# Turning the first group's row maxima for two heads at a time, and taking its units pair by pair

## The chip, the cores and the metric

One Trainium2 chip with eight cores. All eight run the same program on their own rows of the input, and no data passes between them during the run. The metric is the device time of one execution in microseconds, that of the slowest core, as the median over runs. Engines are called PE (TensorE), DVE (VectorE), ACT (ScalarE), POOL (GpSimd) and SP (SyncE, which here only issues DMAs).

## The reference

The input x is 2 x 1024 x 128 in float32. A half-weighted mixture of experts, then attention, then the half-weighted mixture again:

```
x = x + 0.5 * ffn(layernorm(x))          # 16 experts of width 64, top 2, and a shared one
x = x + attn(layernorm(x))
x = x + 0.5 * ffn(layernorm(x))

attn: 16 heads of 8 columns
  scores = q @ k.T / sqrt(8) + slope[head] * min(key - query, 0)
  y      = softmax(scores) @ v
  return y @ W_proj + b_proj
```

## The kernel before

Each core owns 256 queries (OWN, two blocks of 128) of one of the two batches and computes the first mixture and the keys and values for all 1024 positions of that batch, in two slabs of 512. Heads are taken in NG = 4 groups of GH = 4 heads. LAST = 8 groups are worked off: G = 0 to 3 against the first slab of keys (p = 0), G = 4 to 7 against the second (p = 1). A softmax needs the row maximum, and the exponential is of scores with keys in the partitions, so each group goes through two products:

- **Tiles.** tile(b) on PE (L1285) is a 128 x 512 product with queries in the partitions, for one head and one block of queries. DVE takes its maximum over the keys, in the first slab with the decay table added (L976, a custom operation and a read of its accumulator), in the second alone (L969). Eight tiles (SLABS_TILES) make a group; they go round three PSUM banks, so tile b waits for DVE's tile b - 3.
- **Turning the maxima.** POOL splits the eight maxima in two parts and writes them into spare columns of q_blocks (split_maxima, L547 and L549). PE turns the two 128 x 128 blocks (turn_maxima, L1297) into half a bank, ACT copies them to q_turned (maxima, L747), and POOL casts that, one head after the other, into q_heads (heads_less_top, L525). The maxima thereby become extra rows of the product, and scores come out less their maxima.
- **Units.** A unit u is one pair of heads (pair = u % 2) against one tile of 128 keys (w = u // 2). scores(u) on PE (L1320 in the diagonal blocks, L1324 elsewhere) fills a bank, exp(u) on ACT (L754) writes probs, a group has UNITS = 8. For the first two key tiles of a group in the first slab POOL multiplies probs of all four heads with decay_exp (own_tile, L556), which waits for both pairs' exps of that key tile. pv(w) on PE (L1344) sums probs @ v of all four heads for one key tile.

The order on each engine is written out by hand, and each engine works its own list strictly in that order; semaphores link them. On PE, tiles run ahead of the units: after scores(u), PE issues tiles up to min(u + LEAD + 1, 11 + 5 * u // 4), with LEAD = 14. The next group's turn_maxima stands at unit 7 of group 0, unit 6 of group 1 and unit 3 of later groups (TURN_AT, TURN_LATER).

Around group 0 other work is interleaved. ACT makes the heads of groups 2 and 3 out of PSUM (later_heads, L731), copies v, loads the table of Exp with a tiny activation (L804), and between exp(3) and exp(7) normalises the second slab's four tiles (normalise, L670). That needs minus_mean_rstd, which POOL makes in a chain of four small operations (inverse_deviation and minus_mean, L487 to L497) from moments that DVE takes after tile 7. PE turns the normalised tiles at unit 7 and makes the second slab's keys at unit 8. PE also issues matmuls that compute nothing (keep_clock, L1187), to keep itself busy through waits.

These lines set PE's order in the unit loop:

```
for k in range(UNITS):
    u = G * UNITS + k
    if k > 0:
        scores(u)
    ahead = min(u + LEAD + 1, 11 + 5 * u // 4, LAST * SLABS_TILES)
    for b in range(done, ahead):
        tile(b)
    done = max(done, ahead)
    if k == 0:
        scores(u)
```

## Time and profile before

| | us |
|---|---|
| median of 3 runs | 168.15 (167.55 to 168.59) |
| the profiled execution | 167.59 |
| its span on the slowest core, core 6 | 165.5 |
| spans of the eight cores | 163.8 to 165.5 |
| busy in the span: PE | 143.0 (86%) |
| DVE | 104.8 (63%) |
| ACT | 89.4 (54%) |
| POOL | 91.5 (55%) |

Times in the trace count from the start of the span. The rest of an execution's time, 2.1 us, lies around the span. A row of a timeline is an instruction, or several of a kind merged, with its start, its duration and, in brackets, how long its engine had been idle before it and who released it. The ends of matmuls are modelled, so the start of PE's rows says more than their length. The first slab's attention (groups 0 to 3) runs from about 67 to 103, the second slab's to about 141, then the projection and the second mixture follow.

### The profile page before, as it was taken

The numbers are of one execution on the slowest core, as the hardware profiler recorded it, in microseconds if no ns is written. First come the engines' busy times: TensorE is split into PE (matmuls) and PEld (weight loads), VectorE is DVE, ScalarE is ACT, GpSimd is POOL, SyncE is SP. The second block draws the span as 40 slices with busy tenths as digits, with TensorE's granted clock in tenths as the row PEclk, the third lists the DMA queues.
The fourth block names the chain that finished last, engine by engine and source line by source line (L and its number), as shares of the span: only waits on it lengthen the run. The fifth ranks groups of instructions, "written<-read, shape, count | busy, mean of one in ns | idle before, by whom it ended". The sixth has DMA issues, their size and how long they took to land.

```text
span 165.5 us, 2734 instructions; the slowest of 8 cores (163.8 to 165.5 us)
## 1 busy us (share of the span) xinstructions
PE 143.0 (86%) x851; PEld 92.3 (56%) x851; DVE 104.8 (63%) x290; ACT 89.4 (54%) x187; POOL 91.5 (55%) x151
## 2 busy tenths in 40 slices
PE   3967979899999999997989869698989697888981
PEld 1325856576776668655456536354644343658870
DVE  4187868996559466698756757666768111338861
ACT  4035636156564755766955455556666676404740
POOL 8464599389999559528745676733241500020860
PEclk9999999999999999999999999999999999999999
DMA  4899920000000025621203030000000000000001
GB/s 123 218 278 312 306 67 2 4 0 2 0 2 0 4 63 127 152 73 30 63 5 95 0 95 0 0 4 2 0 4 0 0 2 4 0 0 0 4 0 32
DMA packets 6413, 8.57 MB, mean 52 GB/s; under 512 B 800, under 2 KB 4320, under 8 KB 6272
## 3 DMA queue, kind: packets, MB, share of 16 engines
q1 hardware_dynamic: 6400, 8.41, 18.5%
q8 instruction: 7, 0.11, 0.3%
q14 instruction: 6, 0.05, 0.1%
HBM read 5.92 MB, written 0.13 MB: 37 GB/s over the span
## 4 chain that ended last, share of the span: by engine, by line
PE 61%; DVE 11%; ACT 10%; POOL 7%; DMA 4%; issue 4%; SPq 1%; POOLq 1%; DVEq 0%; ACTq 0%
PE psum L1112 15%; PE psum L1344 10%; PE psum L1168 8%; PE psum L1285 6%; PE psum L1324 5%; DMA x<-in_x_dram 4%; ACT probs L754 4%; PE psum L1152 3%; DVE top L969 3%; PE psum L1187 2%; PE psum L1356 2%; PE psum L1297 2%; POOL probs L556 2%; PE psum L1087 1%; DVE x_n L864 1%
## 5 line engine op out<-in xcount | busy, mean ns | idle before, releaser
L754 ACT ACTIVATE probs<-psum 128x512 f32<-128x512 f32 x64 | 35.1, 604 | 18.8 <-PE psum L1324 12.4
L421 POOL TENSOR_TENSOR hidden_low<-hidden,hidden_high 128x512 fp32r<-128x512 f32 (+3 forms) x25 | 28.3, 1135 | 15.8 <-ACT hidden_high L700 15.6
L969 DVE TENSOR_REDUCE top<-psum 128x1 f32<-128x512 f32 x32 | 20.7, 684 | 10.1 <-PE psum L1285 10.1
L1285 PE MATMUL psum<-k_rows,q_heads 128*128 128x512 f32 x64 | 25.7, 415 | 0.0
L976 DVE CUSTOM_DVE_ANT_0 silu<-psum,decay 128x512 f32<-128x512 f32 x32 | 20.3, 685 | 6.4 <-PE psum L1285 6.4
L700 ACT ACTIVATE hidden_high<-hidden 128x512 fp32r<-128x512 f32 (+3 forms) x27 | 15.0, 557 | 13.1 <-DVE hidden L923 13.1
L923 DVE TENSOR_TENSOR hidden<-gated,psum 128x512 f32<-128x512 f32 (+1 forms) x24 | 14.2, 597 | 9.4 <-PE psum L1152 8.7
L1112 PE MATMUL psum<-xT_high,w_gate_up_high 128*128 128x512 f32 (+1 forms) x51 | 19.7, 386 | 0.5 <-DVE gated L906 0.5
L1324 PE MATMUL psum<-q_heads,k_rows 128*128 128x512 f32 x48 | 19.6, 439 | 0.5 <-ACT probs L754 0.3
L525 POOL CAST q_heads<-q_turned 32x256 fp32r<-32x256 f32 x36 | 14.1, 393 | 8.0 <-ACT q_turned L747 6.3
L1112 PE MATMUL psum<-xT_low,w_gate_up_high 128*128 128x512 f32 (+1 forms) x51 | 18.2, 358 | 0.0
L1112 PE MATMUL psum<-xT_high,w_gate_up_low 128*128 128x512 f32 (+1 forms) x51 | 18.2, 357 | 0.0
L1344 PE MATMUL psum<-probs,v 128*32 128x256 f32 x256 | 16.9, 385 | 0.0
L906 DVE TENSOR_TENSOR gated<-silu,psum 128x512 f32<-128x512 f32 (+1 forms) x24 | 14.1, 593 | 2.5 <-ACT silu L693 1.6
L693 ACT ACTIVATE silu<-psum 128x512 f32<-128x512 f32 (+3 forms) x27 | 13.9, 514 | 2.8 <-PE psum L1112 2.8
L1285 PEld LDWEIGHTS psum<-k_rows,q_heads 128*128 128x128 f32 x64 | 11.9, 188 | 5.6 <-issue 2.8
L556 POOL TENSOR_TENSOR probs<-probs,decay_exp 128x512 f32<-128x512 f32 x8 | 10.2, 1277 | 5.6 <-ACT probs L754 5.6
L1324 PEld LDWEIGHTS psum<-q_heads,k_rows 128*128 128x128 f32 x48 | 8.8, 188 | 6.9 <-ACT probs L754 3.9
L1168 PE MATMUL psum<-hidden_high,w_down_high 128*128 128x512 f32 (+3 forms) x27 | 12.3, 457 | 0.0
L1112 PEld LDWEIGHTS psum<-xT_high,w_gate_up_high 128*128 128x128 f32 x51 | 9.7, 190 | 2.9 <-DVE gated L906 1.0
L1192 PE MATMUL psum<-wT 128*128 128x512 bf16 x28 | 9.1, 487 | 2.6 <-DVE wT L1005 2.6
L1344 PEld LDWEIGHTS psum<-probs,v 128*32 128x32 f32 x256 | 6.8, 109 | 6.7 <-issue 2.2
(136 smaller groups left out, 256.4 us busy)
## 6 DMA issues: line engine op xcount, KB each, us to landing
decay_exp<-in_decay_exp_dram SPq DMA_DIRECT2D x1, 1024.0 KB, 12.5
decay<-in_decay_dram SPq DMA_DIRECT2D x4, 256.0 KB, 3.9
raw_rows<-keys_high SPq DMA_DIRECT2D x8, 128.0 KB, 2.6
probs<-in_gate_up_dram SPq DMA_DIRECT2D x1, 640.0 KB, 8.2
x<-in_x_dram SPq DMA_DIRECT2D x2, 256.0 KB, 4.7
probs<-in_down_dram SPq DMA_DIRECT2D x1, 512.0 KB, 6.5
q_all<-in_q_all_dram SPq DMA_DIRECT2D x1, 512.0 KB, 9.6
raw_rows<-keys_low SPq DMA_DIRECT2D x4, 128.0 KB, 2.6
```

Of the source, the lines that this page charges most:

```text
L421: eng.tensor_tensor(hid_parts[1][n % RING][rows, 0:F.width], hid[n % HID][rows, 0:F.width], hid_parts[0][n % RING][rows, 0:F.width].bitcas ...
L525: pool.tensor_copy(q_heads[rows, g, j], q_turned[rows, g]).then_inc(done, 1)
L700: act.activation(hid_parts[0][n % RING][rows, 0:F.width], hid[n % HID][rows, 0:F.width], ACT.Copy).then_inc(F.high_s, 1)
L754: act.activation(probs[:, w % SLOTS, 2 * pair:2 * pair + 2], score_of(u).rearrange("p (j t) -> p j t", j=2), ACT.Exp).then_inc(exp_s, 1)
L923: dve.tensor_tensor(to, gated[e % 2][:, 0:F.width], weights_of(F, e), ALU.mult).then_inc(F.hid_s, 1)
L969: dve.tensor_reduce(top[:, b:b + 1], tile_of(b), AX_X, ALU.max).then_inc(tile_free_s, 1)
L976: dve.tensor_tensor_reduce(junk[:, b % 2], tile_of(b), table, 1.0, -3.0e38, ALU.add, ALU.max, top[:, b:b + 1]).then_inc(tile_free_s, 1)
L1112: ins = pe.matmul(out, w_gu[a][:, at:at + P], xT[b][:, F.cols[s]], start=(k == 0), stop=(k == 2))
L1168: ins = pe.matmul(out_ps[:, 0:F.width], w_dn[a][rows, at:at + C], hid_parts[b][n % RING][rows, 0:F.width], start=(c == 0 and k == 0), stop ...
L1285: pe.matmul(tile_of(b), q_heads[:, g, j, i * P:(i + 1) * P], k_rows[:, g, at:at + SLAB], start=True, stop=True).then_inc(tile_s, 1)
L1324: ins = pe.matmul(score_of(u), k_rows[:, g, at:at + P], q_heads[:, g, heads].rearrange("p j t -> p (j t)"), start=True, stop=True)
L1344: ins = pe.matmul(acc_ps[j * JW:(j + 1) * JW], v_tiles[:, p * TPS + s, at:at + JW], probs[:, w % SLOTS, j], start=(s == 0), stop=(s == TPS ...
```

## The change

Group 0's maxima are split, turned, copied and cast in two halves of two heads, each with its own semaphores: the first half after tile 3, the second after tile 7. Group 0's units run over all four key tiles of heads 0 and 1 first (u = 0 to 3), then over those of heads 2 and 3 (u = 4 to 7). exps_of(w), the count of exps that own_tile and pv wait for, becomes 5 + w in group 0. Bank 5 takes the place of bank 3 for the first units, since bank 3 still holds the later groups' heads. The head copies of groups 2 and 3 on ACT are spread between the first exps, and the table load moves ahead. PE issues nine tiles instead of eleven before the loop, the bound 11 + 5 * u // 4 becomes 9 + 5 * u // 4, and eight keep_clock matmuls go.

The diff, cut to its core (functions on `pool` are POOL's, on `act` ACT's; the last hunks are PE's):

```diff
+        def unit_of(u):
+            w, pair = divmod(u, PAIR)
+            return (u % TPS, u // TPS) if u < UNITS else (w, pair)
         def score_of(u):
+            if u < TPS:
+                return bank[(2, 5)[u % 2]]
...
         def exps_of(w):
-            return PAIR * (w + 1)
+            return TPS + w + 1 if w < TPS else PAIR * (w + 1)
...
+                def first_maxima():
+                    pool.wait_ge(tile_free_s, HALF)
...
+                    pool.tensor_copy(high.bitcast(F32R), tops).then_inc(first_link_s, 1)
+                    pool.wait_ge(first_link_s, 1)
+                    pool.tensor_tensor(low, tops, high, ALU.subtract).then_inc(first_parts_s, 1)
+                    pool.wait_ge(first_copied_s, 1)
+                    heads_of(0, top_rows_s, 0, range(GH // 2))
+                    pool.wait_ge(top_rows_s, GH // 2)
+
+                def second_maxima():
+                    pool.wait_ge(tile_free_s, SLABS_TILES)
...
+                    pool.wait_ge(top_copied_s, 1)
+                    heads_of(0, top_rows_s, 0, range(GH // 2, GH))
+                    pool.wait_ge(top_rows_s, GH)
...
                 plain_heads()
+                first_maxima()
                 round_rows(0, 2)
                 pool.wait_ge(decay_exp_s, 16)
-                split_maxima(0)
-                heads_less_top(0)
+                second_maxima()
                 inverse_deviation(norm2[1])
                 minus_mean(1)
...
+                def first_maxima():
+                    act.wait_ge(first_turned_s, 1)
+                    act.activation(q_turned[0:P // 2, 0], mx_of(0)[0:P // 2], ACT.Copy).then_inc(first_copied_s, 1)
+
+                def second_maxima():
+                    act.wait_ge(top_turned_s, 1)
+                    act.activation(q_turned[P // 2:, 0], mx_of(0)[P // 2:], ACT.Copy).then_inc(top_copied_s, 1)
...
                 sum_out(ffn1, 1)
-                later_heads(2)
+                act.activation(small[:, 1:2], small[:, 0:1], ACT.Exp)
                 values(0)
-                act.activation(small[:, 1:2], small[:, 0:1], ACT.Exp)
-                later_heads(3)
-                maxima(0)
+                later_heads(2, range(2))
+                first_maxima()
+                later_heads(2, range(2, GH))
...
                         exp(u)
+                        if u in (0, 2):
+                            later_heads(3, range(u, u + 2))
+                        if u == 2:
+                            second_maxima()
                         if 3 <= u < 3 + TPS:
                             normalise(1, u - 3)
...
-                for b in range(2, 11):
+                for b in range(2, 7):
                     tile(b)
                     keep_clock(bank[4], 1)
-                turn_maxima(0)
-                pe.wait_ge(v_done_s, 1)
-                keep_clock(aux_ps, 4)
-                done = 11
+                turn_first()
+                for b in range(7, 9):
+                    tile(b)
+                done = 9
...
-                        ahead = min(u + LEAD + 1, 11 + 5 * u // 4, LAST * SLABS_TILES)
+                        ahead = min(u + LEAD + 1, 9 + 5 * u // 4, LAST * SLABS_TILES)
...
+                        if u == 2:
+                            turn_maxima(0)
```

Three places show how instructions move. Line numbers of the changed program are some 30 to 60 higher than those of before; the names are the same.

ACT, from the head copies of group 3 to the first normalised tiles, before. The row with top_turned copies the maxima, those to probs are exps, those to q_heads are later_heads:

```order
L731 ACTIVATE q_heads<-psum 32x256 [waits q_turned]
L731 ACTIVATE q_heads<-psum 32x256 x3
L747 ACTIVATE q_turned<-psum 128x256 [waits top_turned]
L754 ACTIVATE probs<-psum 128x512 [waits scores] x4
L670 ACTIVATE x_n<-x,minus_mean_rstd,rstd 128x128 [waits shift]
L754 ACTIVATE probs<-psum 128x512 [waits scores]
L670 ACTIVATE x_n<-x,minus_mean_rstd,rstd 128x128 [waits shift]
L754 ACTIVATE probs<-psum 128x512 [waits scores]
```

The same place in the change, from the head copies behind the copy of the first half's maxima on:

```order
L766 ACTIVATE q_heads<-psum 32x256 [waits q_turned]
L766 ACTIVATE q_heads<-psum 32x256
L797 ACTIVATE probs<-psum 128x512 [waits scores]
L766 ACTIVATE q_heads<-psum 32x256 [waits q_turned]
L766 ACTIVATE q_heads<-psum 32x256
L797 ACTIVATE probs<-psum 128x512 [waits scores] x2
L766 ACTIVATE q_heads<-psum 32x256 [waits q_turned]
L766 ACTIVATE q_heads<-psum 32x256
L790 ACTIVATE q_turned<-psum 64x256 [waits top_turned]
L797 ACTIVATE probs<-psum 128x512 [waits scores]
L705 ACTIVATE x_n<-x,minus_mean_rstd,rstd 128x128 [waits shift]
```

The copy of the second half (64 partitions, waits top_turned) stands behind three exps, and the first x_n, which waits for POOL's shift, is still behind the fourth.

POOL, from the split of group 0's maxima to the first two own tiles, before. tile_free counts DVE's finished tiles, top_copied ACT's copies:

```order
L547 CAST q_all<-top 128x2x4 [waits tile_free,decay_exp_in]
L549 TENSOR_TENSOR q_all<-top,q_all 128x2x4 [waits top_link]
L525 CAST q_heads<-q_turned 32x256 [waits top_rows,top_copied]
L525 CAST q_heads<-q_turned 32x256 [waits top_rows] x3
L487 TENSOR_SCALAR var_eps<-mean_var 128x4 [waits norm_var,top_rows]
L489 TENSOR_TENSOR rstd<-var_eps,half_power 128x4 [waits norm_eps]
L495 TENSOR_TENSOR minus_mean_rstd<-mean_var,rstd 128x4 [waits norm_rstd]
L497 TENSOR_SCALAR minus_mean_rstd<-minus_mean_rstd 128x4 [waits shift_link]
L556 TENSOR_TENSOR probs<-probs,decay_exp 128x4x128 [waits exp] x2
```

POOL in the change, from the first half's heads to the first own tiles:

```order
L536 CAST q_heads<-q_turned 32x256 [waits top_rows,first_tops_copied]
L536 CAST q_heads<-q_turned 32x256 [waits top_rows]
L529 CAST k_rows<-raw_rows 128x768 [waits rows_0_2,rows_init,top_rows]
L565 CAST q_all<-top 128x2x2 [waits tile_free,decay_exp_in]
L567 TENSOR_TENSOR q_all<-top,q_all 128x2x2 [waits top_link]
L536 CAST q_heads<-q_turned 32x256 [waits top_rows,top_copied]
L536 CAST q_heads<-q_turned 32x256 [waits top_rows]
L498 TENSOR_SCALAR var_eps<-mean_var 128x4 [waits norm_var,top_rows]
L500 TENSOR_TENSOR rstd<-var_eps,half_power 128x4 [waits norm_eps]
L506 TENSOR_TENSOR minus_mean_rstd<-mean_var,rstd 128x4 [waits norm_rstd]
L508 TENSOR_SCALAR minus_mean_rstd<-minus_mean_rstd 128x4 [waits shift_link]
L591 TENSOR_TENSOR probs<-probs,decay_exp 128x4x128 [waits exp] x2
```

The chain from var_eps on, which makes the shift, stands behind the second half's heads, and these wait for ACT's second copy.

PE in group 1, from tile 23 of before to unit 13. L1285 is a tile, L1324 scores, L1344 pv:

```order
L1285 MATMUL psum<-k_rows,q_heads 128x512 [waits tile_free,later_heads]
L1344 MATMUL psum<-probs,v 32x256 [waits exp]
L1344 MATMUL psum<-probs,v 32x256 x3
L1344 MATMUL psum<-probs,v 32x256 [waits exp]
L1344 MATMUL psum<-probs,v 32x256 x3
L1324 MATMUL psum<-q_heads,k_rows 128x512 [waits exp]
L1285 MATMUL psum<-k_rows,q_heads 128x512 [waits tile_free,later_heads,rows_rounded_0]
L1285 MATMUL psum<-k_rows,q_heads 128x512 [waits tile_free,later_heads]
L1324 MATMUL psum<-q_heads,k_rows 128x512 [waits exp]
```

The same place in the change, from the row of tile 21, where the first tile row is one unit's and the later x2 holds tiles 22 and 23:

```order
L1332 MATMUL psum<-k_rows,q_heads 128x512 [waits tile_free,later_heads]
L1401 MATMUL psum<-probs,v 32x256 [waits exp]
L1401 MATMUL psum<-probs,v 32x256 x3
L1401 MATMUL psum<-probs,v 32x256 [waits exp]
L1401 MATMUL psum<-probs,v 32x256 x3
L1381 MATMUL psum<-q_heads,k_rows 128x512 [waits exp]
L1332 MATMUL psum<-k_rows,q_heads 128x512 [waits tile_free,later_heads] x2
L1381 MATMUL psum<-q_heads,k_rows 128x512 [waits exp]
L1332 MATMUL psum<-k_rows,q_heads 128x512 [waits tile_free,later_heads,rows_rounded_0]
```

Tile 23, the last of group 2, stands ahead of pv and scores(12) before, and behind them in the change; tile 24, with its wait for rows_rounded_0, moves one unit further.

## Rows read from the trace of the kernel before

**Rows 1.** The page: span, and the shares of the chain that ended last.

```profile
span 165.5 us, 2734 instructions; the slowest of 8 cores (163.8 to 165.5 us)
...
PE 61%; DVE 11%; ACT 10%; POOL 7%; DMA 4%; issue 4%; SPq 1%; POOLq 1%; DVEq 0%; ACTq 0%
```

**Rows 2.** The chain of waits in order of time: start, us, what.

```profile
77.73 0.60 ACT probs L754
...
96.02 1.26 POOL probs L556
```

**Rows 3.** Timeline of DVE: start, us, instruction, [idle before it <- who ended it].

```profile
69.38 0.69 DVE L976 CUSTOM_DVE_ANT_0 silu<-psum,decay 128x512 f32<-128x512 f32 x1
...
88.21 0.69 DVE L976 CUSTOM_DVE_ANT_0 silu<-psum,decay 128x512 f32<-128x512 f32 x1 [0.50 <-PE psum L1285]
...
90.48 0.69 DVE L976 CUSTOM_DVE_ANT_0 silu<-psum,decay 128x512 f32<-128x512 f32 x1
...
95.55 0.69 DVE L976 CUSTOM_DVE_ANT_0 silu<-psum,decay 128x512 f32<-128x512 f32 x1
...
96.31 1.28 DVE L969 TENSOR_REDUCE top<-psum 128x1 f32<-128x512 f32 x2
```

**Rows 4.** Timeline of POOL, 72 to 90.

```profile
72.65 0.20 POOL L547 CAST q_all<-top 128x8 fp32r<-128x8 f32 x1 [2.14 <-DVE top L976]
...
74.12 1.76 POOL L525 CAST q_heads<-q_turned 32x256 fp32r<-32x256 f32 x4 [0.98 <-ACT q_turned L747]
75.97 0.22 POOL L487 TENSOR_SCALAR var_eps<-mean_var 128x4 f32<-128x4 f32 x1
...
77.88 2.53 POOL L556 TENSOR_TENSOR probs<-probs,decay_exp 128x512 f32<-128x512 f32 x2
80.37 0.19 POOL L547 CAST q_all<-top 128x8 fp32r<-128x8 f32 x1
...
82.66 1.76 POOL L525 CAST q_heads<-q_turned 32x256 fp32r<-32x256 f32 x4 [1.04 <-ACT q_turned L747]
...
88.97 0.20 POOL L547 CAST q_all<-top 128x8 fp32r<-128x8 f32 x1 [1.37 <-DVE top L976]
```

**Rows 5.** Timeline of ACT, 71 to 85.

```profile
71.27 1.56 ACT L731 ACTIVATE q_heads<-psum 32x256 fp32r<-32x256 f32 x4
73.68 0.38 ACT L747 ACTIVATE q_turned<-psum 128x256 f32<-128x256 f32 x1 [0.85 <-PE psum L1297]
75.62 0.60 ACT L754 ACTIVATE probs<-psum 128x512 f32<-128x512 f32 x1 [1.56 <-PE psum L1320]
76.54 1.79 ACT L754 ACTIVATE probs<-psum 128x512 f32<-128x512 f32 x3 [0.32 <-PE psum L1320]
78.22 0.48 ACT L670 ACTIVATE x_n<-x,minus_mean_rstd,rstd 128x128 f32<-128x128 f32 x1
...
82.22 0.38 ACT L747 ACTIVATE q_turned<-psum 128x256 f32<-128x256 f32 x1
84.22 0.60 ACT L754 ACTIVATE probs<-psum 128x512 f32<-128x512 f32 x1 [1.62 <-PE psum L1320]
```

**Rows 6.** Timeline of PE, 73 to 98.

```profile
73.21 0.43 PE L1297 MATMUL psum<-early,q_all 128*128 128x128 f32 x2
...
89.44 0.63 PE L1285 MATMUL psum<-k_rows,q_heads 128*128 128x512 f32 x2
...
91.02 0.38 PE L1297 MATMUL psum<-early,q_all 128*128 128x128 f32 x2
...
97.87 0.41 PE L1297 MATMUL psum<-early,q_all 128*128 128x128 f32 x2 [1.63 <-POOL q_all L549]
```

**Rows 7.** Busy time and granted clock (PEclk) by stretch: core 6, then core 1.

```profile
core 6: us, PE busy (x) PEld busy (x) DVE busy (x) ACT busy (x) POOL busy (x), PEclk, DMA share, GB/s
...
94.00:98.00 4.00, 2.37 (x14) 1.81 (x14) 3.26 (x9) 2.06 (x4) 2.78 (x6) 1.00 0.26 66
...
20.00:30.00 10.00, 8.85 (x32) 5.96 (x33) 6.11 (x24) 4.58 (x8) 7.67 (x6) 0.83 0.18 46
```

33 lines of the change are left out of this document (27 added, 6 removed).

## Prediction

> **What bounds the kernel now.** I read the page's chain of waits first: PE carries 61% of it, DVE, ACT and POOL 28% together [rows 1]. So no engine is full; what counts is which hand-over comes last. The chain in order of time gives the places. Group 0 runs through ACT's exponentials, and group 2 through POOL's product with the decay table, then PE's turn of the next maxima [rows 2]. The timelines of the four engines then give the lags from engine to engine.
>
> Names: tile b is one 128x512 product whose row maximum DVE takes; eight tiles make a group. exp(u) is the exponential of one unit; scores(u) is its product on PE. Group 0 has units 0 to 7.
>
> Before, group 0 goes like this. POOL splits the eight maxima at 72.65 [rows 4], PE turns them at 73.21 [rows 6], ACT copies at 73.68 [rows 5], POOL writes four head slices from 74.12 [rows 4], exp(0) runs at 75.62 [rows 5]. From there ACT is full until its copy of the next maxima at 82.22: the exponentials and the four normalised tiles x_n, the first at 78.22 [rows 5]. POOL's heads at 82.66 [rows 4] let exp(8) run at 84.22 [rows 5]. **exp(8) is the point at which I settle the account of group 0**, since the three exps before 78.22 and all that follows depend on ACT's order.
>
> **Part 1, an earlier start.** The first turn needs tiles 0 to 3 only. Tile 3 is at 69.38 on DVE [rows 3]. From a group's last tile on DVE to POOL's split is 0.76 us (88.21 to 88.97) [rows 3, 4]. From split to turn 0.56, to ACT's copy 0.47, to the heads 0.44, to exp(0) 1.50 (72.65, 73.21, 73.68, 74.12, 75.62) [rows 4 to 6]. So exp(0) runs at 69.38 + 0.76 + 0.56 + 0.47 + 0.44 + 1.50 = 73.1, **2.5 us earlier**. ACT does not hold it: its load, its copy of v and eight head copies end at 71.27 + 1.56 = 72.8 now [rows 5]; with six of the eight behind the copy of maxima they end at 72.8 - 6 x 0.39 = 70.5, and the copy is due at 71.2.
>
> What costs nothing: the extra turn (2 matmuls), the second split and the second 64-partition copy lie in waits of PE, POOL and ACT. Eight clock-keeping matmuls go, which ran while PE waited. round_rows(0, 2) moves behind the first heads on POOL; POOL was idle for 2.14 us before the split anyway [rows 4]. No DMA waits for it (the load of row group 3 waits for the first two roundings), and tile 16, which needs it, comes only at unit 7.
>
> **Part 2, what is queued behind what.** This decides it. In the change ACT's order is exp(0), two head copies, exp(1), exp(2), two head copies, the copy of the second pair's maxima, exp(3), x_n. An exp costs 0.56 from start to start (76.54 to 78.22 for three) and a head copy 0.39 (1.56 for four) [rows 5]. So the second copy is at 73.1 + 3 x 0.56 + 4 x 0.39 = 76.35. POOL stands in front of it since about 74: its heads for that pair start at 76.8 (lag 0.44) and take 0.93, half of the 1.85 for four (74.12 to 75.97) [rows 4]. **Behind these heads on POOL stands the chain that makes minus_mean_rstd.** It begins at 75.97 now, and the next POOL work starts at 77.88, so it takes 1.91 [rows 4]. In the change it begins at 77.7 and ends at 79.6. ACT's second copy ends at 76.7 and exp(3) at 77.3; then ACT waits with x_n for 2.4 us, and every later exp is queued behind it, and with them the scores that need their banks. x_n starts at about 79.7 in place of 78.22: 1.5 us late, with 2.5 us won before it and 4.0 lost.
>
> Second, POOL's own_tile(0) now needs exp(4), as the units take all key tiles of one pair first; before it needed exp(1) and ran at 77.88 [rows 4]. exp(4) ends one x_n (0.48) and one exp (0.60) behind 79.7, less 0.1 of overlap: 80.7. own_tile(0) is at 80.8, the two take 2.49 until the split of group 1 (77.88 to 80.37) [rows 4]: split at 83.3, turn at 83.85, ACT's copy at 84.3. Before it stood at 82.22 [rows 5]. **exp(8) is 2.1 us late, at 86.3.** As bounds: 2.5 with the pieces laid end to end and no overlap, 1.5 if only x_n's lateness counts; that ACT does not wait at all is a rival, below.
>
> **Part 3, two tiles fewer in hand.** The tiles ahead go from 11 + 5u/4 to 9 + 5u/4. Up to unit 18 PE is two tiles behind, each tile one or more units later; from unit 24 both formulas meet u + 15.
> - Group 2's maxima need tile 23. Its place moves behind scores(12), to where tiles 24 and 25 stand (PE 89.44) [rows 6]; DVE's tile goes from 88.21 to 90.48 [rows 3]. Split at 90.48 + 0.76 = 91.24, turn at 91.8, in place of 91.02 [rows 6]: **0.8 late**, on top of 2.1, because PE's queue stands behind that turn. Bounds 0 and 0.9.
> - Group 3's need tile 31, now two tiles later on DVE: from 95.55 past one small copy to where the reductions at 96.31 stand, the second one about 96.95 less the copy, say 96.8 [rows 3]. Split at 97.56, turn at 98.1, against 97.87 [rows 6]: **0.3 late**. Bounds 0 and 0.4.
> - The two tiles are caught up between units 20 and 24, where PE sets the pace. Before they ran ahead of unit 0, beneath a wait. Two tiles side by side show 0.63 for both [rows 6], so one more costs 0.25 to 0.3: **0.5**. Bounds 0 (if PE waits anyway) and 0.7 (if DVE, at 0.69 a tile, holds the bank).
>
> Sum: 2.1 + 0.8 + 0.3 + 0.5 = **3.7 us**. From group 3 on the order is that of before, each group waits for its predecessor (POOL at 96.02, then PE) [rows 2], and I see nothing that absorbs it. The profiled execution took 167.59: 171.3. The median of the runs stands 0.6 above that execution, so about 171.9 on that base. I take 171.5, between the two.
>
> **The clock, weighed.** The profile has PE busy for only 2.37 of 4 us between 94 and 98 at a granted clock of 1.00, with a wait of 1.63 us in it [rows 6, 7]. In the change PE waits about 1.8 us for scores(4): exp(1) ends at 75.0, scores(3) and tile 11 behind it by 75.9, and the second pair's heads come at 77.7. That is hardly worse. So my sum has nothing for the clock. The Trainium skill (TensorE: Matmul & The Clock Gate, section "Why this matters for your kernels") advises against idle stretches between bursts of matmuls, as the clock goes back to its lower level after them; by that rule taking out eight filler matmuls works against this change, and the sum would be that of the third rival.
>
> **Rivals.**
> 1. *The delay of group 0 alone*: PE has room behind exp(8), so that the missing tiles and the catching up cost nothing. For it: PE and DVE have waits of a microsecond in groups 1 and 2. Against: group 2's split stood at 88.97 and was wanted 0.56 ahead of 91.02 [rows 4, 6], which is 1.5 us of room, and tile 23 loses 2.3. 167.6 + 2.1 = 169.7.
> 2. *Not slower*: ACT does not wait at x_n, because minus_mean_rstd is ready by the end of exp(3). Then ACT's work runs on from 73.1: 2.5 us earlier with four head copies and one copy more (1.56 + 0.38) leaves 0.5 us of gain, 167.1. It decides from the point where POOL's chain ends before 77.3. Against: the order on POOL puts it behind a copy that ACT makes after three exps.
> 3. *The clock falls* in the waits of group 0. Core 1 had 0.83 granted over ten microseconds at 20 to 30 [rows 7], which is 1.7 us of full work lost. 171.3 + 1.7 = 173.0.
>
> **How the numbers follow.** The forecast has 0.65 (its own range 170.4 to 172.6), rival 1 0.15, rival 2 0.09, rival 3 0.07, and 0.04 for what I haven't seen. The predicted time is that of the forecast. The range takes in rival 1 and the upper bounds (2.5 + 0.9 + 0.4 + 0.7 = 4.5 over 168.15, 172.7) and leaves out rivals 2 and 3. One per cent is what a measurement of this kernel can tell from no change; 1% above the median is 169.8. Rival 1 lies on that line, and I count half of it on either side. Slower by over 1%: 0.65 + 0.07 + 0.075 and 0.015 of the rest, 0.81. Within 1%: 0.075, 0.06 of rival 2 (0.5 us is less than 1%) and 0.015, 0.15. Faster: 0.03 of rival 2 and 0.01, 0.04.
>
> **What would show it.** In the profile after: exp(0) near 73.1 (part 1); on ACT an idle stretch of some 2.4 us before the first x_n, released by POOL, x_n near 79.7 (part 2); POOL's first own_tile near 80.8 and exp(8) near 86.3; PE waiting for POOL's split at the turn of group 2 (part 3). From group 3 on each group as long as before. If x_n starts before 78.3, the forecast is wrong at part 2, and the time falls to rival 2. If exp(8) is late by 2.1 but the end by no more, part 3 is wrong.

## The result, and the profile after

| | before | after |
|---|---|---|
| median of 4 runs each, us | 168.14 (167.55 to 168.59) | 175.19 (174.91 to 175.98) |
| the profiled execution | 167.59 | 175.98 |
| its span on the slowest core | 165.5 (core 6) | 173.6 (core 0) |

The ratio is 1.0427 (95%: 1.0387 to 1.0467). The change is slower, as forecast, but by 7.0 us where 3.4 were forecast (171.5), and outside the range of 169.6 to 172.8. Some executions of most kernels here are slow ones, some per cent longer with a lower granted clock on one core or one die, and the ratios leave them out.

The page of the profile after, with the lines that answer to [rows 1]:

```profile
span 173.6 us, 2728 instructions; the slowest of 8 cores (169.8 to 173.6 us)
...
PEclk9999999999999999996599997969999999999997
...
PE 58%; DVE 11%; POOL 8%; ACT 7%; issue 6%; DMA 6%; SPq 3%; POOLq 1%; DVEq 0%; ACTq 0%
```

Two things are new in it. The cores now lie 3.8 us apart, and the granted clock dips to 0.5 to 0.7 of full speed about the middle of the span. The spans and mean clocks of the single cores:

```profile
core: us from the first to the last instruction, mean granted TensorE clock
core 0: 173.6 us, clock 0.955
...
core 3: 170.7 us, clock 0.977
```

**Are the predicted steps in it?** Core 0's attention begins 0.62 us earlier in its span than that of core 6 before (its first tile starts at 66.36, there at 66.98), so 0.62 is added to its times to set them beside the predicted ones. ACT's timeline, answering to [rows 5]:

```profile
72.53 0.60 ACT L797 ACTIVATE probs<-psum 128x512 f32<-128x512 f32 x1 [0.77 <-PE psum L1377]
...
75.72 0.38 ACT L790 ACTIVATE q_turned<-psum 64x256 f32<-64x256 f32 x1
76.12 0.60 ACT L797 ACTIVATE probs<-psum 128x512 f32<-128x512 f32 x1
79.09 0.49 ACT L705 ACTIVATE x_n<-x,minus_mean_rstd,rstd 128x128 f32<-128x128 f32 x1 [2.37 <-POOL minus_mean_rstd L508]
...
87.02 0.60 ACT L797 ACTIVATE probs<-psum 128x512 f32<-128x512 f32 x1 [2.69 <-PE psum L1377]
```

With the 0.62 added, exp(0) stands at 73.15 (predicted 73.1), the second copy at 76.34 (76.35), x_n at 79.71 (79.7) behind an idle stretch of 2.37 us (2.4) that POOL's shift ends. Part 1 and the first half of part 2 are there to a tenth. POOL's timeline, answering to [rows 4]:

```profile
76.16 0.85 POOL L536 CAST q_heads<-q_turned 32x256 fp32r<-32x256 f32 x2 [2.97 <-ACT q_turned L790]
77.11 0.23 POOL L498 TENSOR_SCALAR var_eps<-mean_var 128x4 f32<-128x4 f32 x1
...
80.14 2.52 POOL L591 TENSOR_TENSOR probs<-probs,decay_exp 128x512 f32<-128x512 f32 x2 [1.09 <-ACT probs L797]
82.59 0.21 POOL L582 CAST q_all<-top 128x8 fp32r<-128x8 f32 x1
...
95.02 0.20 POOL L582 CAST q_all<-top 128x8 fp32r<-128x8 f32 x1 [4.61 <-DVE top L1023]
```

The chain behind the heads is what x_n waits for: heads 76.16, then var_eps, rstd and the rest without a pause. The own tiles stand at 80.76 (80.8), group 1's split at 83.21 (83.3). But exp(8) is at 87.64, where 86.3 was predicted, and group 2's split at 95.64 where 91.24 was. PE's timeline, answering to [rows 6], shows what happened between:

```profile
77.16 0.48 PE L1377 MATMUL psum<-q_heads,k_rows 128*128 128x256 f32 x2 [1.97 <-POOL q_heads L536]
...
80.11 0.80 PE L1381 MATMUL psum<-q_heads,k_rows 128*128 128x512 f32 x1 [1.56 <-ACT probs L797]
80.71 0.63 PE L1332 MATMUL psum<-k_rows,q_heads 128*128 128x512 f32 x1
...
83.25 0.66 PE L1346 MATMUL psum<-early,q_all 128*128 128x128 f32 x2 [0.19 <-POOL q_all L584]
83.84 1.94 PE L1401 MATMUL psum<-probs,v 128*32 128x256 f32 x16
...
90.32 1.16 PE L1291 MATMUL psum<-late,xT 128*128 128x128 f32 x8 [1.60 <-DVE keys_low L992]
...
95.66 0.41 PE L1346 MATMUL psum<-early,q_all 128*128 128x128 f32 x2 [0.69 <-POOL q_all L584]
...
102.81 0.41 PE L1346 MATMUL psum<-early,q_all 128*128 128x128 f32 x2 [1.92 <-POOL q_all L584]
```

The same engine before (core 6), at the first heads, at group 0's pv and at the second slab's values:

```profile
75.11 0.47 PE L1320 MATMUL psum<-q_heads,k_rows 128*128 128x256 f32 x2 [0.54 <-POOL q_heads L525]
...
81.84 1.07 PE L1344 MATMUL psum<-probs,v 128*32 128x256 f32 x16
...
86.54 1.16 PE L1244 MATMUL psum<-late,xT 128*128 128x128 f32 x8 [0.63 <-DVE keys_low L945]
```

In the change PE of core 0 waits twice in a short time, 1.97 us for the second pair's heads and 1.56 us for the exp behind x_n. From the second wait on a tile takes 0.63 in place of 0.39, and the sixteen pv of group 0 take 1.94, where before they took 1.07. That is the clock. Busy time and granted clock (PEclk) by stretch on the same core, answering to [rows 7]:

```profile
core 0: us, PE busy (x) PEld busy (x) DVE busy (x) ACT busy (x) POOL busy (x), PEclk, DMA share, GB/s
76.00:80.00 4.00, 1.40 (x7) 1.03 (x7) 2.16 (x8) 1.61 (x5) 2.49 (x6) 0.93 0.00 0
80.00:84.00 4.00, 3.70 (x14) 2.34 (x18) 1.40 (x4) 3.31 (x9) 3.64 (x5) 0.50 0.12 32
84.00:88.00 4.00, 4.00 (x25) 2.12 (x22) 1.31 (x4) 1.11 (x3) 1.57 (x4) 0.72 0.12 34
88.00:92.00 4.00, 2.40 (x20) 1.79 (x22) 2.00 (x6) 1.97 (x4) 1.27 (x1) 1.00 0.21 53
```

Between 76 and 80 PE is busy for 1.40 of 4 us, and then 0.50 is granted, the lower of its two levels (1.2 GHz). The Trainium skill (TensorE: Matmul & The Clock Gate, section "Why this matters for your kernels") advises against idle stretches between bursts. The trace agrees in kind, but the page warns of longer ones than these: here a single wait of 1.97 us was enough on some cores, as the next paragraph shows. The prediction had named that rule and then counted nothing for it in its sum.

Core 0 is not typical of the order of events. On it the clock falls during the second wait. On cores 1, 2 and 3 PEclk in stretches of 0.5 us shows it down 9.9 to 10.7 us behind the start of tile 0, that is within the first wait (8.8 to 10.8), and the second wait is then only 0.49, as PE does the work ahead of it more slowly. So the first wait alone can bring the clock down, with the eight fillers out. Cores 0, 4, 5 and 6 came through it and fall in the second; core 7 falls between the two. PE of core 3, whose first tile is at 67.48:

```profile
78.29 0.77 PE L1377 MATMUL psum<-q_heads,k_rows 128*128 128x256 f32 x2 [1.98 <-POOL q_heads L536]
...
81.25 0.79 PE L1381 MATMUL psum<-q_heads,k_rows 128*128 128x512 f32 x1 [0.49 <-ACT probs L797]
```

**A ruler for what follows.** On each core I take the start of tile 0 as zero and note where PE turns the maxima of each group (L1297 before, L1346 after), the start of the row in PE's timeline less that of tile 0's. Where a group is turned twice (group 0 in the change) the second turn is meant. The stretch from the last turn to the end of the span is nearly the same everywhere (36.1 to 36.5), so a delay that reaches the last turn is a delay of the end. Group numbers are those of the maxima:

| us from tile 0 | 0 | 1 | 2 | 3 | 4 | 5 | 7 (last) |
|---|---|---|---|---|---|---|---|
| before, core 6 (the eight cores agree within 0.06) | 6.23 | 14.54 | 24.04 | 30.89 | 39.43 | 46.98 | 62.05 |
| after, core 3 (clock falls once) | 7.39 | 16.91 | 28.01 | 35.18 | 44.38 | 51.91 | 67.02 |
| after, core 4 (twice) | 7.39 | 16.89 | 29.06 | 36.22 | 46.85 | 54.40 | 69.44 |
| after, core 0 (three times) | 7.39 | 16.89 | 29.30 | 36.45 | 47.08 | 56.06 | 71.11 |

Core 0 is 71.11 - 62.05 = 9.1 later at its last turn; less its 0.6 earlier start and a tail shorter by 0.3 (36.13 against 36.47) that is the 8.1 us between the spans. Core 3 is only 5.0 later. The clock's share is thus up to 4.1 us on top of some 5.

### The profile page after: what moved, and what is told of

Its sections match the earlier page's. It is cut to its first block, busy times and chain, and to the rows that moved or that the text cites. A ratio compares the mean times of both kernels' runs of the same rounds, so it can differ in the third digit from the quotient of the medians.

```text
span 173.6 us, 2728 instructions; the slowest of 8 cores (169.8 to 173.6 us)
## 1 busy us (share of the span) xinstructions
PE 145.8 (84%) x845; PEld 94.4 (54%) x845; DVE 104.0 (60%) x290; ACT 90.1 (52%) x188; POOL 91.9 (53%) x153
## 4 chain that ended last, share of the span: by engine, by line
PE 58%; DVE 11%; POOL 8%; ACT 7%; issue 6%; DMA 6%; SPq 3%; POOLq 1%; DVEq 0%; ACTq 0%
PE psum L1159 14%; PE psum L1401 11%; PE psum L1215 7%; DMA probs<-in_gate_up_dram 6%; PE psum L1332 6%; PE psum L1381 5%; DVE top L1016 4%; PE psum L1199 3%; PE psum L1346 2%; PE psum L1234 2%; ACT probs L797 2%; PE psum L1413 2%; POOL probs L591 1%; PE psum L1291 1%; DVE hidden L970 1%
## 5 line engine op out<-in xcount | busy, mean ns | idle before, releaser
L1332 PE MATMUL psum<-k_rows,q_heads 128*128 128x512 f32 x64 | 26.5, 433 | 0.0
L1381 PE MATMUL psum<-q_heads,k_rows 128*128 128x512 f32 x48 | 21.1, 470 | 2.4 <-ACT probs L797 2.1
L1401 PE MATMUL psum<-probs,v 128*32 128x256 f32 x256 | 19.4, 429 | 0.0
L1332 PEld LDWEIGHTS psum<-k_rows,q_heads 128*128 128x128 f32 x64 | 13.0, 208 | 4.8 <-issue 2.0
L1381 PEld LDWEIGHTS psum<-q_heads,k_rows 128*128 128x128 f32 x48 | 9.5, 203 | 10.3 <-ACT probs L797 6.5
L1401 PEld LDWEIGHTS psum<-probs,v 128*32 128x32 f32 x256 | 7.3, 118 | 7.7 <-issue 3.9
```

What stands on the lines that cost most here:

```text
L1332: pe.matmul(tile_of(b), q_heads[:, g, j, i * P:(i + 1) * P], k_rows[:, g, at:at + SLAB], start=True, stop=True).then_inc(tile_s, 1)
L1381: ins = pe.matmul(score_of(u), k_rows[:, g, at:at + P], q_heads[:, g, heads].rearrange("p j t -> p (j t)"), start=True, stop=True)
L1401: ins = pe.matmul(acc_ps[j * JW:(j + 1) * JW], v_tiles[:, p * TPS + s, at:at + JW], probs[:, w % SLOTS, j], start=(s == 0), stop=(s == TPS ...
```

## Experiments

Two theories stand against each other. **Order**: instructions come later than the sum said, through waits that I did not count. **Clock**: the waits of group 0 are as predicted, but the granted clock falls in them, and this costs the rest. A third point is which part of the change brings the clock down, the missing fillers or the new waits. Ratios are against runs of before on the same chip. For each kernel the ruler and the number of cores whose clock falls in group 0 (7 to 20 us behind tile 0), about group 3's turn (32 to 40) and about group 4's (40 to 52) are given, from PEclk in stretches of 4 us on all eight cores. The ratio is over several executions, the ruler and the falls are of the one that was profiled, so a difference of one or two cores between kernels says little:

| | ratio (95%) | last turn, lowest and highest core | falls 7 to 20 | 32 to 40 | 40 to 52 |
|---|---|---|---|---|---|
| before | 1 | 61.99, 62.05 | 0 | 0 | 0 |
| the change | 1.0427 (1.0387 to 1.0467) | 67.02, 71.11 | 8 | 4 | 3 |
| the change again | 1.0432 (1.0348 to 1.0515) | 66.90, 71.19 | 8 | 3 | 2 |
| chain ahead | 1.0283 (1.0199 to 1.0366) | 65.28, 68.62 | 5 | 3 | 5 |
| fillers | not usable, see there | 66.91, 69.86 | 0 | 4 | 4 |
| eleven tiles | 1.0218 (1.0124 to 1.0312) | 65.18, 66.43 | 8 | 0 | 0 |
| before without eight keep_clocks | 1.0019 (0.9924 to 1.0115) | 62.70, 64.26 | 8 | 1 | 0 |
| fillers in both places | 1.0295 (1.0237 to 1.0353) | 66.95, 68.42 | 0 | 0 | 4 |
| keys_low early | 1.0392 (1.0335 to 1.0449) | 67.44, 70.17 | 8 | 7 | 7 |
| keep_clocks back | 1.0422 (1.0374 to 1.0471) | 67.02, 69.41 | 8 | 1 | 4 |
| fillers and eleven tiles from unit 3 | 1.0172 (1.0125 to 1.0219) | 64.11, 65.71 | 0 | 1 | 0 |
| chain, own tiles by pair, eleven tiles, fillers | 0.9935 (0.9892 to 0.9978) | 61.42, 62.98 | 0 | 2 | 0 |

**Fillers in the waits.** The change with 22 matmuls of 256 columns that compute nothing, in the three waits of group 0; bank 6 is idle there.

```diff
+                        if u == 4:
+                            pe.wait_ge(ffn1.x_s, NS)
+                        fill({4: 10, 6: 8}.get(u, 0))
...
+                            fill(4 if G == 0 else 0)
```

> The changed kernel, with 22 matmuls of 256 columns that compute nothing put in PE's waits of group 0 (10 ahead of scores(4), 8 ahead of scores(6), 4 ahead of the turn of group 1's maxima), every other instruction in its place. Theory 'clock' (a part of the loss is TensorE's clock at its lower level at 76 to 87 and again later): granted clock 1.00 from 76 to 88 on every core, the 16 pv matmuls there 1.0 us in place of 1.9, later falls gone or fewer; 2.5 to 3.5 us come back, 171.7 to 172.7, which is near the sum on record before the result (171.5) plus the wait for keys_low (1.0). Rival 'waits alone' (the clock's falls lie in slack): 175.2, or slower by the fillers.

The clock stays at 1.00 on all eight cores for 32 us behind tile 0, and on three cores to the end. Those three (2, 3 and 6) show the order alone: 7.39, 16.90, 27.98, 35.14, 44.33, 51.86 and 66.91 (core 3). **Order costs 66.91 - 62.03 = 4.9 us, without any fall of the clock.** The whole kernel's time tells nothing: its four executions took 173.83 to 179.44 (171.7 to 172.7 were expected), and in the profiled one core 0 had lost 3 us before tile 0, where the program is that of the change. The same fillers stand in two later kernels that took 173.64 to 174.74 and 170.23 to 171.66. The waits of core 3 with the fillers in them (L1238):

```profile
73.67 1.35 PE L1238 MATMUL psum<-xT_high,w_gate_up_high 128*128 128x256 f32 x10
75.81 0.47 PE L1381 MATMUL psum<-q_heads,k_rows 128*128 128x256 f32 x2 [0.79 <-POOL q_heads L536]
...
82.24 1.07 PE L1405 MATMUL psum<-probs,v 128*32 128x256 f32 x16
...
87.64 1.16 PE L1295 MATMUL psum<-late,xT 128*128 128x128 f32 x8 [1.59 <-DVE keys_low L992]
```

The pv are back at 1.07. ACT's exp(8) on that core is at 84.35 - 65.00 = 19.35 behind tile 0, where the prediction has 86.3 - 66.98 = 19.3 and core 0 of the change 87.02 - 66.36 = 20.7:

```profile
84.35 0.60 ACT L797 ACTIVATE probs<-psum 128x512 f32<-128x512 f32 x1 [1.62 <-PE psum L1381]
```

PE's wait for keys_low stays at 1.59: it comes from the order. A second thing to see is that group 1's turn is at 16.90 in both kernels. The fall in group 0 costs nothing there, since POOL's own tiles set that turn; it costs up to 29.30 - 27.98 = 1.3 at group 2's turn, where full clock comes back late, and nothing where it comes back early (27.98 on core 2 of the change run again). The later falls cost 1.4 to 1.5 each: 47.08 - 36.45 = 10.63 against 44.33 - 35.14 = 9.19, and 56.06 - 47.08 = 8.98 against 7.53.

**The change once more, and fillers in both places.** On another chip the change ran again, beside the kernel above with six fillers of 512 columns more ahead of group 3's turn.

```diff
+                            if G == 2:
+                                pe.wait_ge(exp_s, score_before(u + 1) + 1)
+                                keep_clock(score_of(u + 1), 6)
```

> The changed kernel as it is, to have its time beside the experiments of the same chip. On record: 175.2 against 168.1. Theory 'order and clock': on every core the turns of the maxima of groups 1 to 4 come 0.9 to 4 us later, measured from tile 0, than on a core whose clock stays at 1.00 throughout, and the time is that of the core with the most falls, 175 with a larger spread than before's. Rival 'one bad profile': spans and clocks like those of before on most cores.

> The changed kernel with the fillers of e2 in group 0 and six filler matmuls of 512 columns more in PE's wait ahead of the turn of group 3's maxima (1.92 us in the changed kernel, 1.63 before). Theory 'both waits lower the clock': granted clock 1.00 from tile 0 to the end of attention on every core; measured from tile 0 the turns of groups 1 to 4 stand on all cores where they stood on the undisturbed cores of e2 (16.9, 28.0, 35.2, 44.3), 4.9 us behind before at the end; time 172.5 to 173.3 where before has 168.1. Rival 'fillers shift the falls elsewhere': falls of the clock at later waits of 1.6 us, and 175 or more.

The change gave 176.16 us there and the filled kernel 174.12, at the same order: **the fillers give 2.0 us back, by the metric**. That is the part of the clock's price that they remove, since falls are left in the filled kernel too. With both fills no core falls until 44 us, and group 4's turn is at 44.3 to 44.4 on all of them; four still fall behind it and end 1.5 later, so the expected clock of 1.00 throughout and the expected 172.5 to 173.3 us were both missed. 4.9 us of order over 168.14 is 1.029, and 1.0295 is measured; that agreement is partly luck, as four cores still lose a further 1.5 in it. Another way to the clock's price is to take the order from the whole: 175.19 - 168.14 - 4.9 = 2.15. On core 2 of the filled kernel the wait ahead of group 3's turn, 1.92 in the change, has shrunk to 0.50:

```profile
100.55 1.57 PE L1234 MATMUL psum<-xT_high,w_gate_up_high 128*128 128x512 f32 x6
102.62 0.41 PE L1350 MATMUL psum<-early,q_all 128*128 128x128 f32 x2 [0.50 <-POOL q_all L584]
```

No core of eight falls about group 3's turn with that wait filled; four do with the fillers of group 0 alone. Ahead of group 4's turn PE waits 1.76 to 1.78 us in every kernel with the lower bound and 1.63 in every kernel with the bound of eleven. Falls come behind it in each of the former (two to seven cores) and in none of the latter. No kernel fills that wait, so that it is the cause is likely and not shown.

**The chain ahead.** The chain for minus_mean_rstd goes between the second split and POOL's wait for ACT's second copy.

```diff
                 def second_maxima():
...
+                    inverse_deviation(norm2[1])
+                    minus_mean(1)
+                    pool.wait_ge(shift_s, 2)
                     pool.wait_ge(top_copied_s, 1)
...
-                inverse_deviation(norm2[1])
-                minus_mean(1)
```

> The changed kernel, with one move on POOL: the chain that makes minus_mean_rstd (var_eps to shift) stands ahead of the wait for ACT's copy of the second pair's maxima instead of behind it. Changed kernel 175.2, before 168.1. Theory 'order' (ACT's wait of 2.4 us at the first x_n costs the path): x_n starts right behind exp(3), 2.4 earlier, own_tile(0) some 1.8 earlier, PE's longest wait in group 0 stays 2.0 (for scores(4)) but the second one shrinks; the time falls by 1.8 at least, and by up to 4 if the shorter waits also keep TensorE's clock up: 171 to 173.4. Rival 'clock by missing fillers' (the clock falls whenever the eight clock-keeping matmuls are missing, whatever the waits): the clock of group 0 falls as in the changed kernel, and no more than 1.8 comes back. Rival 'the wait is hidden': within 0.5 of 175.2.

ACT's timeline on core 3, whose clock stays up through group 0:

```profile
76.30 0.38 ACT L791 ACTIVATE q_turned<-psum 64x256 f32<-64x256 f32 x1
...
77.20 0.48 ACT L706 ACTIVATE x_n<-x,minus_mean_rstd,rstd 128x128 f32<-128x128 f32 x1
78.31 0.60 ACT L798 ACTIVATE probs<-psum 128x512 f32<-128x512 f32 x1 [0.63 <-PE psum L1378]
```

x_n follows exp(3) without the wait of 2.37. Group 1's turn goes from 16.90 to 15.22, so **the chain behind the heads is worth 1.7 us** of the 2.35 by which that turn was late (16.90 against 14.55). Core 5, whose only fall is in group 0, keeps the 1.7 to its last turn (65.28 against 66.95). The last version below takes back the rest, with several edits at once. Behind group 1's turn each step here is as long as in the change (26.32 - 15.22 = 11.10), which part 3 has to answer for. The second wait of 1.56 us is gone here and only the first is left (2.03), and the clock falls in group 0 on five cores in place of eight, then later on seven. The time, 173.8, is just above the 171 to 173.4 that were expected.

**Eleven tiles from the start.** Only the bound is put back.

```diff
-                        ahead = min(u + LEAD + 1, 9 + 5 * u // 4, LAST * SLABS_TILES)
+                        ahead = min(u + LEAD + 1, 11 + 5 * u // 4, LAST * SLABS_TILES)
```

> The changed kernel, with the bound of the tiles ahead back at 11 + 5u/4 (nine tiles ahead of the loop stay). Theory 'tiles late': the turn of group 2 is no more held by tile 23 (0.9), that of group 3 not by tile 31 (0.3), no two extra tiles between units 20 and 24 (0.66), and keys_low, which DVE does behind tile 20, is not late for values(1) (1.0); 2.5 to 3 us come back, 172.2 to 172.7, more if a fall of the clock goes with them. Rival 'tiles have slack, only group 0 and the clock count': within 0.7 of 175.2.

The second half's turn is held up by the tiles now ahead of it (9.1 to 9.6, from 7.4), and group 1's turn by 1.0. In return the steps behind it are no longer than those of before: on core 1, 27.19 - 17.92 = 9.27 (before 9.50), then 6.83 and 8.54 (6.85 and 8.54). The time, 172.8, is at the upper end of what was expected. No core falls after 20 us. So the two tiles fewer are right in group 0 and wrong behind it.

**keys_low early.** DVE's list makes keys_low(1) behind tile 20. With the lower bound tile 20 comes at unit 10 where it had come at unit 8, and keys_low goes with it, past the place at which PE wants it for the second slab's values. DVE before (core 6), and after (core 0):

```profile
85.74 0.75 DVE L945 SCALAR_TENSOR_TENSOR keys_low<-psum,late,keys_high 128x512 f32<-128x512 f32 x1 [1.05 <-ACT keys_high L714]
```

```profile
88.29 0.69 DVE L1023 CUSTOM_DVE_ANT_0 silu<-psum,decay 128x512 f32<-128x512 f32 x1 [0.48 <-PE psum L1332]
...
88.90 0.69 DVE L1023 CUSTOM_DVE_ANT_0 silu<-psum,decay 128x512 f32<-128x512 f32 x1
...
89.51 0.75 DVE L992 SCALAR_TENSOR_TENSOR keys_low<-psum,late,keys_high 128x512 f32<-128x512 f32 x1
```

Before, keys_low ran as soon as ACT had made keys_high. After, it stands behind two tiles of 0.69 that have themselves to wait for PE, and PE waits 1.60 where it had waited 0.63. The experiment moves it two tiles up in DVE's list:

```diff
-                    if b == 20:
+                    if b == 18:
```

> The changed kernel with DVE's keys_low(1) behind tile 18 instead of tile 20, nothing else. Theory 'keys_low stands behind two late tiles': PE's wait for keys_low ahead of values(1) goes from 1.60 us to about 0.7, and from the turn of group 1 to that of group 2 it is 10.3 us on a core with an undisturbed clock, in place of 11.1; about 0.8 us of the time comes back, or more if the shorter wait spares a fall of the clock. Rival 'hidden behind tile 23': the wait moves to the turn of group 2 and nothing comes back.

On core 2 the wait is gone back to what it was before:

```profile
87.03 1.16 PE L1291 MATMUL psum<-late,xT 128*128 128x128 f32 x8 [0.63 <-DVE keys_low L992]
```

and group 1's turn to group 2's takes 27.02 - 16.89 = 10.13 in place of 11.09. **keys_low behind tile 20 costs 0.96 us.** The metric can't tell whether it comes back: 1.0392 stands beside 1.0432, well within the intervals. On the slowest core the last turn is 1.0 earlier than in the change run again (70.17, 71.19), but seven cores fall about group 3's turn and seven again about group 4's, more than in the change, so that part of the gain may go to the clock.

**Before, without the eight keep_clocks.** The kernel before, with what the change takes out of PE's fillers and nothing else.

```diff
-                    keep_clock(bank[4], 1)
+                    if b < 7:
+                        keep_clock(bank[4], 1)
...
-                keep_clock(aux_ps, 4)
```

> The kernel of before without the same eight clock-keeping matmuls that the change removes (four between tiles 7 and 10, four ahead of scores(0)). Theory 'the waits make the clock fall, not the missing fillers alone': PE's waits there stay under 1.6 us, the clock stays at 1.00, the time is that of before, 168.1 within 0.4. Rival 'fillers': the clock falls behind 73, a core's clock mean below 0.98, and 1.5 us or more are lost.

I had expected the clock to stay up, and it falls on all eight cores, each with the same wait of 1.47. PE in group 0 on core 2, and the clock there:

```profile
72.92 0.77 PE L1320 MATMUL psum<-q_heads,k_rows 128*128 128x256 f32 x2 [1.47 <-POOL q_heads L525]
```

```profile
68.00:72.00 4.00, 2.97 (x9) 1.24 (x8) 3.93 (x15) 2.95 (x7) 0.93 (x4) 0.99 0.25 70
72.00:76.00 4.00, 2.92 (x10) 2.50 (x11) 2.83 (x13) 1.69 (x3) 3.47 (x9) 0.50 0.17 46
```

The fillers are gone between the tiles as well as behind the turn, and the wait of 0.54 for the heads (75.11 on core 6 above) is one of 1.47. The last turn comes 0.7 to 2.2 us later, but the ratio of 1.0019 (0.9924 to 1.0115) can't tell that from nothing: by time alone the run is inconclusive, and the trace decides that the fillers carry the clock in the order of before.

**Keep_clocks back in the change.** Six of the eight, four ahead of scores(0) and one behind each of the two next tiles.

```diff
+                pe.wait_ge(first_copied_s, 1)
+                keep_clock(bank[4], 4)
...
+                        if u in (1, 2):
+                            keep_clock(bank[4], 1)
```

> The changed kernel with six of the eight removed clock-keeping matmuls put back where PE waits early in group 0: four ahead of scores(0), one behind tile 9 and one behind tile 10. The waits for scores(4) and scores(6), 2.0 and 1.6 us, stay empty. e4 (before without the eight) showed falls on all cores from 8 to 16 us behind tile 0, so the missing fillers are now a candidate of their own. Theory 'the two later waits alone lower the clock': falls between 8 and 20 us behind tile 0 on nearly all cores as in the changed kernel, time 175.5 to 176.5. Rival 'the fillers alone': clock at 1.00 there, and 173 to 174 as in e5.

All eight cores still fall in group 0; on three of them (0, 2 and 4) the clock is back after half the time. PE's waits there are 1.97 and 1.56 where the clock falls late. On core 3, where it falls early, the second is shorter:

```profile
76.71 0.47 PE L1377 MATMUL psum<-q_heads,k_rows 128*128 128x256 f32 x2 [1.97 <-POOL q_heads L536]
...
79.66 0.79 PE L1381 MATMUL psum<-q_heads,k_rows 128*128 128x512 f32 x1 [1.15 <-ACT probs L797]
```

So each is enough by itself to bring the clock down: the fillers' removal in the order of before, and the new waits with six of the eight fillers back. 1.0422 is the change's own ratio, within the interval.

**Fillers, and eleven tiles from unit 3 on.** Nine tiles where the second turn needs PE, eleven behind it.

```diff
-                        ahead = min(u + LEAD + 1, 9 + 5 * u // 4, LAST * SLABS_TILES)
+                        ahead = min(u + LEAD + 1, (9 if u < 3 else 11) + 5 * u // 4, LAST * SLABS_TILES)
```

> The changed kernel with the fillers of e2 in group 0, and with the bound of the tiles ahead back at 11 + 5u/4 from unit 3 on (9 up to unit 2, so that the second pair's turn is not held). Theory 'part 3 with keys_low': measured from tile 0 on an undisturbed core the turn of group 1 stays at 16.9, that of group 2 comes at 26.2 (9.3 later, in place of 11.1), group 3 at 33.0 (6.8), group 4 at 41.6 (8.55), so that 2.7 us of the 4.9 come back; no wait over 1.63 is left behind group 1, so fewer falls; 170.5 to 171.5 where before has 168.2 to 169.5. Rival 'group 0 sets all of it': turn of group 4 past 43.5.

The turns are at 16.90, 26.2, 33.0 and 41.6, as was expected, the last at 64.1 to 64.2 on seven cores, with a clock of 1.00, and the time of 170.8 lies in the expected 170.5 to 171.5. Core 2 falls once about 35 us and ends at 65.71, behind a wait that is not longer than before's:

```profile
100.49 0.41 PE L1350 MATMUL psum<-early,q_all 128*128 128x128 f32 x2 [1.63 <-POOL q_all L584]
```

This splits the 4.9: **64.15 - 62.03 = 2.1 us are group 0's, 66.95 - 64.15 = 2.8 are the two tiles fewer behind it.** PE no longer waits for POOL at group 2's turn, where it waited 0.70 with the lower bound (0.69 on core 0 above).

**A version that takes all of this.** The chain ahead, group 0's own tiles in four halves (so that the first two need the first pair's exps only), two x_n behind exp(3), eleven tiles from unit 3 on, and four fillers in place of 22.

```diff
+                def own_pair(s, pair):
+                    pool.wait_ge(exp_s, TPS * pair + s + 1)
+                    block_ = probs[:, s, 2 * pair:2 * pair + 2, s * P:(s + 1) * P]
+                    ins = pool.tensor_tensor(block_, block_, decay_exp[:, 2 * pair:2 * pair + 2], ALU.mult)
+                    ins.then_inc(decayed_s if pair == 1 else own_first_s, 1)
...
-                        if 3 <= u < 3 + TPS:
-                            normalise(1, u - 3)
+                        for n in {3: (0, 1), 4: (2,), 5: (3,)}.get(u, ()):
+                            normalise(1, n)
...
+                            fill(4)
```

> The changed kernel mended at each step that was found wrong: POOL's chain ahead of its wait for ACT's second copy (e1), its own tiles of group 0 done by pairs of heads as their exponentials come (four products of 128x256), x_n of tiles 0 and 1 both behind exp(3), the bound of the tiles ahead back at 11 + 5u/4 from unit 3 on, and four filler matmuls ahead of scores(4). Theory 'these were the losses': the turn of group 1 is at 13.9 to 14.5 us behind tile 0 (before 14.56), that of group 2 at 23.2 to 24, the clock stays at 1.00, and the time is 167.3 to 168.2, equal to before or 0.5% below. Rival 'the early start cannot be kept': turn of group 1 past 14.8 and a time above before's, since POOL has four products where it had two, and ACT three copies more.

POOL on core 3:

```profile
76.09 0.24 POOL L509 TENSOR_SCALAR minus_mean_rstd<-minus_mean_rstd 128x4 f32<-128x4 f32 x1
76.70 0.85 POOL L537 CAST q_heads<-q_turned 32x256 fp32r<-32x256 f32 x2 [0.37 <-POOL minus_mean_rstd L509]
77.64 2.85 POOL L593 TENSOR_TENSOR probs<-probs,decay_exp 128x256 f32<-128x256 f32 x4
80.44 0.20 POOL L586 CAST q_all<-top 128x8 fp32r<-128x8 f32 x1
```

The shift is ready ahead of the heads, and the own tiles start right behind these. The four halves take 2.85 where two whole ones took 2.52, but they wait for nothing. Turns are at 7.39, 14.25, 23.51, 30.34, 38.89 and 61.49: group 1's is 0.3 ahead of before, the last 0.55. The ratio is 0.9935 (0.9892 to 0.9978), 0.65% below before. It counts seven of twelve executions, and 15 of before's 17; over all of them the medians are 169.03 and 169.50 and the means 169.9 and 169.5, since in three executions one core ends some 7 us late with a mean clock of 0.943. In the profiled one that core has lost the clock long before tile 0. So **the order is ahead of before by 0.55 us, and that the kernel is faster on the whole is not shown**. Two cores of the profiled execution also fall at 32 us, behind a wait of 1.63, which costs them 1.5 each. The edits were tried together only, so no share of the gain goes to any one of them.

## Why the prediction was right and wrong

**Part 1, right.** exp(0) came at 73.15 for 73.1. The forecast that a gain of 2.5 us at the head of the chain would be lost a few instructions later held.

**Part 2, right to the end of its sum.** x_n at 79.71 (79.7), own tiles at 80.76 (80.8), group 1's turn at 83.25 + 0.62 = 83.87 (83.85). The term of 2.1 us for group 0 is measured by itself with the clock up and the bound of eleven: 2.1. The chain ahead confirms most of its cause, with 1.7 us for the chain alone; that the rest is the own tiles' wait for exp(4) fits the trace and was not tried by itself. exp(8) at 87.64 in place of 86.3 is the clock, not the order: with the fillers it stood at 19.35 behind tile 0, as predicted.

**Part 3, the turns right, a producer left out.** By the ruler, at full clock:

| term | predicted | measured |
|---|---|---|
| group 2's turn, tile 23 | 0.8 | 10.13 - 9.26 = 0.87 (keys_low early, against fillers and eleven tiles from unit 3) |
| group 3's turn, tile 31 | 0.3 | 7.16 - 6.83 = 0.33 |
| catching up | 0.5 | 9.19 - 8.54 = 0.65 |
| keys_low behind tile 20 | not in the sum | 11.09 - 10.13 = 0.96 |

The first three give 1.85 where 1.6 stood. They are measured against kernels with the bound of eleven, whose step to group 2's turn is itself 0.24 shorter than before's (9.26 against 9.50). The step that failed is the list of what the two tiles move: it asked which maxima a turn needs, and not what else hangs in DVE's list at a tile's number. keys_low(1) hangs at tile 20. The order's sum was 3.7 and should have been 4.9. Even without the clock, 168.14 + 4.9 = 173.0 lies just above the range, whose upper bound had 0.7 for the catching up and nothing for this.

**The clock, wrong.** "Hardly worse", and so nothing in the sum, is the second step that failed. I compared one wait of about 1.8 us with one of 1.63 that had left the clock at 1.00 [rows 6, 7]. The wait itself was estimated well (1.97), but taking it as harmless was wrong: with the fillers out it alone brought the clock down on cores 1, 2 and 3, and with the chain ahead, where it is the only long wait of group 0, on five of eight. Besides, the second wait, behind x_n, I had worked out on ACT and not carried over to PE, where it is up to 1.56 us and comes 3 us after the first; and the fillers that I costed at nothing were what held the clock up in the order of before. The third rival described this and got 0.07, at a price of 1.7 us. By the metric the clock costs some 2.0 us (what the fillers gave back, the change and the filled kernel on one chip), and 4.1 by the ruler on the core with three falls. The falls about group 3's turn I did not foresee at all: the wait there is 1.92, where it had been 1.63 [rows 6], since the order had made it longer. Nor was 1.63 a safe mark. It left the clock at 1.00 in the one profiled execution of before, and with the same wait one core of eight fell in before without eight keep_clocks, one with fillers and eleven tiles from unit 3, and two in the last version.

**The sum after the fact**: 168.14 + 2.1 (group 0) + 1.85 (the turns) + 0.96 (keys_low) + 2.0 (clock) = 175.1, against 175.19. Each term was measured after the result, the first four as differences on one ruler, so that the sum closes is no test of them; the last is the least certain.

**The rivals.** The first, that group 0's delay stays alone (169.7), fell: the two tiles cost 2.8 more. The second, not slower, named the right point, whether POOL's chain ends ahead of exp(3); but with the chain there, the kernel was still slower by 2.8%, so it needed the own tiles, the bound and a few fillers as well. The third was right in kind and too small.

## What to carry to other kernels

When a bound moves tiles in one engine's list, go through every other list for work tied to a tile's number; a step that belongs to another chain (keys_low here) moves along. When a reordering makes a wait of PE, look at all waits near it on PE itself and ask what filled them before, and price the fall of the clock from the rows at its lower level. A wait that one profiled execution came through is not thereby safe: look at all cores, and at more than one execution. Where cores lose the clock each in its own place and the slowest sets the time, price the worst core and not the mean.

## What the runs showed of the hardware

The waits of PE that go with a fall are shorter than I had thought. In the kernel before, a wait of 1.63 us ahead of group 3's turn left the clock at 1.00 on all cores; in four other kernels with the same 1.63 there none, one, one and two cores of eight fell behind it. 1.92 there took it from four of eight in the change, and in the other kernels with the lower bound and no filler at that place one to seven cores fell. In group 0, with the eight fillers out, a single wait of 1.97 took it from three cores of the change and from seven when it ran again, before the second wait had begun, and 1.47 sufficed on all eight where the fillers between the tiles ahead of it had gone too. The same program on eight cores does not fall in one place: in one execution of the change a core fell once, another three times, 4 us apart at the end, with the same waits to a few hundredths up to the first fall. At the lower level (0.50) sixteen pv took 1.94 us for 1.07, and a tile 0.63 for 0.39.

Fillers need not be many. 22 small matmuls of 256 columns in three waits (some 3.2 us of PE in all) kept 1.00 on all eight cores through group 0, and four (0.66 us) did so in the last version, where 0.50 us of waiting was left behind them. They held nothing up: the turns of the kernel with 22 fillers are those of the change on the cores where the clock had come back early (16.90, 27.98, 35.14 and 44.33 on core 3 with fillers; 16.89, 27.98, 35.14 and 44.34 on core 2 of the change run again).
